# Key and value projections of a cross-attention: full-array products in place of four column tiles

## The diff under test

`k_matmul` and `v_matmul` each issued a product as four column tiles: 32 columns of the weights, written to 32 partitions of the bank. After the change each is one matmul over all 128 columns (125 for a tile of keys). The moving data, the banks, the order and the semaphores are the same.

```diff
             def k_matmul(u, n, bank):
-                for g in range(GROUPS):
-                    rows_ = slice(32 * g, 32 * g + 32)
-                    last = nc.tensor.matmul(ps[rows_, bank, 0:KC], wts[:, WK2, rows_],
-                                            ctx_buf[u][:, n * KC:(n + 1) * KC], start=True, stop=True)
-                return last
+                return nc.tensor.matmul(ps[:, bank, 0:KC], wts[:, WK2, :], ctx_buf[u][:, n * KC:(n + 1) * KC],
+                                        start=True, stop=True)
 
             def v_matmul(u, n, bank):
                 for i in range(4):
                     t = 4 * n + i
-                    for g in range(GROUPS):
-                        z = min(32 * g + 32, KW)
-                        last = nc.tensor.matmul(ps[32 * g:z, bank, i * P:(i + 1) * P],
-                                                ctx_buf[u][:, t * KW + 32 * g:t * KW + z], wts[:, WV2, :],
-                                                start=True, stop=True)
+                    last = nc.tensor.matmul(ps[0:KW, bank, i * P:(i + 1) * P], ctx_buf[u][:, t * KW:(t + 1) * KW],
+                                            wts[:, WV2, :], start=True, stop=True)
                 return last
```

## What the kernel has to compute

```python
def _L0_xattn_ref(Q, K, V, mask, Wq, bq, Wk, bk, Wv, bv, Wo, bo):
    q = (Q @ Wq.T + bq).reshape(B, Sq, N_HEADS, HEAD_DIM).transpose(0, 2, 1, 3)
    k = (K @ Wk.T + bk).reshape(B, Sk, N_HEADS, HEAD_DIM).transpose(0, 2, 1, 3)
    v = (V @ Wv.T + bv).reshape(B, Sk, N_HEADS, HEAD_DIM).transpose(0, 2, 1, 3)
    scores = jnp.einsum('bhqd,bhkd->bhqk', q, k) / jnp.sqrt(jnp.asarray(HEAD_DIM, q.dtype))
    scores = scores + mask
    attn = jax.nn.softmax(scores, axis=-1)
    out = jnp.einsum('bhqk,bhkd->bhqd', attn, v)
    return out.transpose(0, 2, 1, 3).reshape(B, Sq, D_MODEL) @ Wo.T + bo
```

## Baseline

| what | value |
|---|---|
| median of the runs | 425.67 us |
| profiled execution: own time / span of its profile | 425.01 us / 423.7 us |
| TensorE matmuls busy | 400.9 us (95%) |
| TensorE weight loads busy | 313.3 us (74%) |
| ScalarE busy | 257.1 us (61%) |
| VectorE busy | 199.5 us (47%) |
| L1177, scores: matmuls busy | 93.0 us |
| L1193, products: matmuls busy | 85.9 us |
| L1032, value projections: matmuls busy | 51.2 us, 1536 records |
| L1023, key projections: matmuls busy | 49.2 us, 384 records |
| L1368, exponentials on ScalarE: busy / idle before | 179.4 us / 79.8 us, of which 79.1 us waiting for L1177 |

### Profiler output for the unedited kernel

One profiled execution on the slowest core, in us unless ns is written; L12 is line 12 of the kernel. 1 busy time (PEld: TensorE's weight loads), 2 busy tenths in 40 slices (PEclk: granted clock), 3 DMA queues, 4 the chain that ended last, 5 costly groups with the idle time before them and its releaser, 6 DMA issues.

```text
span 423.7 us, 17749 instructions
## 1 busy us (share of the span) xinstructions
PE 400.9 (95%) x8039; PEld 313.3 (74%) x8039; DVE 199.5 (47%) x494; ACT 257.1 (61%) x310; POOL 48.8 (12%) x62
## 2 busy tenths in 40 slices
PE   8798799999999999999999999999989999999992
PEld 5574476686686686686686686686868899999991
DVE  2588656446446446446446446445674421111114
ACT  5446656766766766766766766766676326444450
POOL 4402000000000000000000000204020024222003
PEclk9999999999999999999999999999999999999997
DMA  7700202211211211211211211013000021111001
GB/s 205 214 5 2 74 5 76 76 27 53 76 20 61 76 21 59 76 26 54 76 25 54 76 28 52 3 43 114 2 0 2 2 99 51 52 50 51 0 2 50
DMA packets 7102, 21.53 MB, mean 51 GB/s; under 512 B 1145, under 2 KB 3458, under 8 KB 7026
## 3 DMA queue, kind: packets, MB, share of 16 engines
q1 hardware_dynamic: 7026, 20.37, 15.0%
HBM read 19.91 MB, written 0.46 MB: 48 GB/s over the span
## 4 chain that ended last, share of the span: by engine, by line
PE 79%; issue 8%; DVE 5%; ACT 5%; POOL 1%; DMA 1%; POOLq 0%; ACTq 0%; DVEq 0%
PE ps L1177 20%; PE ps L1193 17%; PE ps L1032 10%; PE ps L1023 10%; PE ps L1959 8%; PE ps L1935 6%; PE ps L900 2%; ACT probs L1368 2%; ACT hid L2026 1%; PE ps L713 1%; DMA contexts_or_experts<-in_experts 1%; PE ps L678 1%; DVE inv L840 1%; PE ps L1207 1%; ACT L2026 1%
## 5 line engine op out<-in xcount | busy, mean ns | idle before, releaser
L1368 ACT ACTIVATE probs<-ps,shift 125x896 f32<-125x896 f32 x192 | 179.4, 1005 | 79.8 <-PE ps L1177 79.1
L1177 PE MATMUL ps<-q_own,k_t 32*125 32x224 f32 x1536 | 93.0, 369 | 1.7 <-ACT probs L1368 1.7
L1177 PEld LDWEIGHTS ps<-q_own,k_t 32*125 32x125 f32 x1536 | 65.0, 181 | 38.6 <-ACT probs L1368 28.4
L1193 PEld LDWEIGHTS ps<-probs,values 125*32 125x32 f32 x3072 | 75.2, 110 | 19.0 <-issue 13.4
L1193 PE MATMUL ps<-probs,values 125*32 125x168 f32 (+1 forms) x3072 | 85.9, 260 | 0.2 <-ACT probs L1368 0.2
L2026 ACT ACTIVATE hid<-ps,b 128x512 f32<-128x512 f32 (+1 forms) x72 | 42.8, 636 | 46.6 <-PE ps L1935 46.5
L1959 PE MATMUL ps<-contexts_or_experts,hid 128*128 128x128 f32 x504 | 59.1, 275 | 1.0 <-DVE acc L2124 0.6
L1959 PEld LDWEIGHTS ps<-contexts_or_experts,hid 128*128 128x128 f32 x504 | 58.4, 192 | 1.9 <-ACT hid L2026 1.5
L1042 DVE COPY values<-ps 125x512 f32<-125x512 f32 x46 | 31.8, 692 | 45.8 <-PE ps L1032 45.2
L1032 PE MATMUL ps<-wts,contexts_or_experts 128*32 128x128 f32 (+1 forms) x1536 | 51.2, 274 | 0.8 <-DVE shift L1401 0.8
L1023 PE MATMUL ps<-contexts_or_experts,wts 128*32 128x500 f32 x384 | 49.2, 587 | 1.4 <-DVE q_t L1416 0.7
(11 more groups left out here) (159 smaller groups left out, 239.7 us busy)
## 6 DMA issues: line engine op xcount, KB each, us to landing
contexts_or_experts<-in_ctx_t SPq DMA_DIRECT2D x16, 750.0 KB, 4.4
contexts_or_experts<-in_experts SPq DMA_DIRECT2D x9, 512.0 KB, 3.2
x_and_y_cross<-in_mask SPq DMA_DIRECT2D x1, 656.2 KB, 12.2
const<-in_constants SPq DMA_DIRECT2D x1, 580.0 KB, 12.7
xt<-in_x_t SPq DMA_DIRECT2D x2, 224.0 KB, 2.6
xn<-in_x SPq DMA_DIRECT2D x1, 448.0 KB, 7.1
wts<-in_w_t SPq DMA_DIRECT2D x1, 384.0 KB, 5.1
out<-x_and_y_cross SPq DMA_DIRECT2D x1, 256.0 KB, 2.8
```

Of the source, the lines that this page charges most:

```text
L1177: last = nc.tensor.matmul(ps[0:KW, bank, at:at + GW], k_t[u][rows_, t * KW:(t + 1) * KW], q_own[u][rows_, :, :].rearrange("p h s -> p (h s ...
L1193: last = nc.tensor.matmul(ps[32 * g:32 * g + 32, OUT_BANK, at:at + w], values[u][0:KW, t, VC * h:VC * h + 32], probs[j % 2][0:KW, bank, fi ...
L1368: nc.scalar.activation(probs[j % 2][0:KW, 2 * pair:2 * pair + 2, :], ps[0:KW, 2 * pair:2 * pair + 2, 0:2 * GW], ACT.Exp, bias=shift[u][0:K ...
```

## Timing with the edit

The kernel now needs 3.6% more time.

The kernel takes 440.57 us, the median of four runs (440.29 to 441.90), against 425.46 us before: 15.1 us more, a ratio of 1.0362 with an interval of 1.0337 to 1.0388.

The account below looks back on a forecast made before the run. TensorE was taken to set the pace: 0.7 us lost at seams, perhaps 0.2 for longer bodies, about 0.1 back from each of two units, used as 0.75 us a batch; over 15 batches 425.7 + 11 = 437 us, range 427 to 443.

Parts of the forecast that it names:

- TensorE sets the pace and what it loses counts nearly in full: Cross-attention: ScalarE's exponentials idle 79.8 us, 79.1 awaiting scores, so a projection's start-to-start time on TensorE counts nearly in full.
- no streaming is saved: Projections: four column tiles already run side by side; one full-array pass over the same 500 columns needs about 0.84 us.
- fewer instructions do not help: Projections on TensorE: issuing fewer instructions gains nothing, since the array is what is full; no size given.
- each projection loses 0.12 us at its border with a product: At the one seam each projection shares with a product: about 0.12 us lost, six in a batch making 0.7 us.
- longer projections may add 0.2 us a sequence: Inside the projections: longer bodies may add 0.2 us a batch.
- ScalarE's hold on two of the four units gives back 0.1 us each: Two units with one projection each are held partly by ScalarE and give back about 0.1 us each.
- full-width loads might hide behind the running tiles, ending at 423 us: Projection seams stay tight, saving some 0.03 us for each of 96 projections: about 423 us; faster by over 0.5% given 0.13.

## Review

### Why it got slower, and what the prediction had right and wrong

The main cause is the change of tiling at the borders of the projections. The products with the values run in four column tiles of 32 columns, and the projections did too. A piece of work in the same tiling starts before the one ahead has ended (by 0.17 to 0.19 us in the profile, which models the ends), and its first weight load begins earlier still (0.05 us at a projection behind a product), so that load and start-up are covered. When the projections became full-array, each got a border with a product at which the tiling changes, and there only 0.07 us of that overlap were left. Four entries from a product to a projection in each sequence cost 0.50 us more (0.05 of it because two of the products now begin with an uncovered load of their own and take 1.36 us instead of 1.33 or 1.34), and two exits to a product 0.22 us beyond the projection's own growth; 0.72 us together. Another 0.46 us are the projections themselves, 0.06 to 0.09 us longer each, because the first load stands uncovered and is longer: a 128-column load takes 188 ns where a 32-column one takes 110, and the first matmul of a full-array key projection takes 687 ns, the second 582. 0.12 us are given back, 0.10 of them where TensorE had been waiting for ScalarE. That is 1.06 us a sequence of 15.85 us, and over some 14 steady sequences the 15.1 us that were measured.

Two tests carry it. With two column tiles of 64 columns the kernel took 436.7 us against 425.8 us, and from a product to a projection it was 1.29 us, the same as with full-array products (1.16 with tiles of 32 columns). With column tiles and full-array products alternating inside the value projections alone it took 451.1 us, while with all values full-array it took 434.4 us: the time goes with the number of changes and not with the number of full-array products. The Trainium skill, in the section on tiling modes of "TensorEngine Tiling (Array Packing)", states what such a change does: "Changing tiling mode (not just tile) drains the TensorE". The traces agree as far as they reach: 0.07 us of overlap where the tiling changes, 0.17 to 0.19 where it doesn't; whether those 0.07 us are real or come from the modelled ends, they do not show.

Point by point:

- That TensorE sets the pace and what it loses counts nearly in full: right. ScalarE's idle time before the exponentials went from 79.8 to 95.2 us, 15.4 us, with 15.1 us on the clock.
- That no streaming is saved: right. Three key projections in a row, with no other work between, took 2.72 us tiled and 2.68 us full-array. The four tiles did run side by side.
- That fewer instructions do not help: right as far as these runs show; 1440 matmul records fewer, and 16.7 us more of busy TensorE.
- That each projection loses 0.12 us at its border with a product, 0.7 us a sequence: right in place and size; the traces show 0.72 us.
- That longer projections may add 0.2 us a sequence: this is the term that was mis-sized. They add 0.46 us, all six of them, also at the borders with the scores, which had only 0.07 us of overlap before. The profile before had the sizes: a 32-column load takes about 110 ns, a 128-column load about 190 ns, and the difference stands uncovered once per projection.
- That ScalarE's hold on two of the four units gives back 0.1 us each: half wrong. One of them gave back 0.10 us (from the scores to the next key 1.45 us before, 1.35 after); the other, where TensorE had hardly been waiting, gave 0.01 (from the scores to the product 1.36 us before, 1.35 after).
- So the forecast of 437 us was 3.6 us short of 440.6, with both misses pointing the same way: 0.26 us a sequence too little for the longer projections and 0.08 us too much given back. Its terms make 0.72 us a sequence and not the 0.75 that was used, and it counted 15 sequences at the full price where the traces show some 14 steady ones; both happened to bring it nearer.
- That full-width loads might hide behind the running tiles, ending at 423 us: it did not happen within the loop. Between full-array neighbours ahead of the loop it did: there full-array projections start 0.10 us sooner behind their neighbour and let the next start 0.12 us sooner.

### What to carry to other kernels

A product that would fill the whole array can still belong in column tiles, when its neighbours in time are column-tiled: count the borders at which the tiling changes, here about 0.11 us of lost overlap each, before counting instructions. A wider first weight load lengthens the piece behind such a border besides (by 0.06 to 0.09 us from 32 to 128 columns), so where borders can't be avoided, few long pieces of one tiling are better than many short ones. Read such work from start to start in the timeline; TensorE's busy share was 95% in every one of these kernels.

### What the runs showed of the hardware beyond that

The overlap that is lost at a border does not depend on how different the two tilings are: going from tiles of 32 columns to tiles of 64 or of 128 took the same 1.29 us from start to start, and the borders with the scores, which are in row tiles, show the same 0.07 us of overlap in the kernel before and in the kernel after. Each change inside the value projections, with column tiles and full-array products alternating, cost about 0.18 us. Changes in quick succession need not be dearer than single ones for that: 0.11 us are the lost overlap, and the rest fits the first load behind the change, as the first matmul there took 374 ns (full-array) or 297 ns (tiled) against 273 ns for the later ones.
